# Layer 3: routing in the projection, placing and experts ahead of the attention, combination in the last stage

## The chip, the core and the metric

One core of a Trainium2 chip runs the whole program as one launch. The metric is the device time of a run in microseconds; lower is better. The engines are TensorE (PE), VectorE (DVE), ScalarE (ACT), GpSimd (POOL) and SyncE (SP); each takes its own instructions in order, and they meet at semaphores. Transfers issued by SP, ACT and POOL go on queues of their own and share the core's 16 DMA engines.

## What is computed

Four layers run over x of 4 x 512 tokens with 512 features. Each takes a layer norm and adds an attention part and a feed-forward part to x. Layer 3, cut to what matters:

```python
def layer3(x):                                   # x: (4, 512, 512)
    xn = layernorm(x)
    q, k, v = xn @ wq.T, xn @ wk.T, xn @ wv.T    # 32 heads of 16
    o = softmax(causal(rope(q) @ rope(k).T / 4)) @ v
    attn = o @ wo.T
    scores = softmax(xn @ router_w + router_b) + router_bias     # 16 experts in 4 groups
    idx = top2(masked_to_the_best_2_groups(scores))
    y = sum(scores[e] * ((silu(xn @ ew1[e] + eb1[e]) * (xn @ ew2[e] + eb2[e])) @ ew3[e] + eb3[e]) for e in idx)
    z = (silu(xn @ sw1 + sb1) * (xn @ sw2 + sb2)) @ sw3 + sb3    # shared expert
    return x + attn + y + z
```

The routing, the experts and the shared expert take xn alone and not the attention's output. Layer 2 has the same kind of attention (8 heads of keys) and another feed-forward part.

## The kernel before

`layer3` (L2640) calls six blocks one after the other. Each block is a program per engine, and at its end all engines meet: the next block starts when the last transfer that the block waits for has landed and its semaphores are cleared.

`project` (L1062) goes over four batches of four token tiles of 128. It normalises rows, turns them (XT), and multiplies them by one weight of 512 x 1536 (12 matmuls of 512 columns a tile). VectorE rotates queries and keys out of PSUM (`rotation`), GpSimd combines the halves, TensorE turns them back one tile later (`turn_heads`, at the places of `HEADS_AT`), ScalarE and VectorE split them into two parts (`high`, `low`). The turns use two PSUM banks in the order that `uses` lists, so that each use waits until the one two places before it was read. The rows of the next batch are turned during tiles 2 and 3 (`NEXT_AT`). SP writes out, per batch, xn, the turned rows (`xt_d`), values, queries and keys, in the loop at L1217. V has a single buffer: ScalarE's first eviction of values in a batch waits until the batch before is stored (L1279). The same function serves layer 2.

`Entry` (L979) holds the attention's tables and first operand buffers, so that the first groups can be loaded while the projection still runs: `early` stacks (queries and keys of a group, six transfers each, `load_stacks` L1045) and two values (`load_v` L1057). SP issues these loads at the top of its turn for batch 2 (L1218), as soon as batch 0's stores are done. `early` is 4 in layer 2 and 1 in layer 3. GpSimd fills constant rows of the stacks in `prepare` (L1028).

`attend` (L1481) goes over 32 groups (batch and group of 4 heads) in software pipeline: maxima of scores two groups ahead, scores, exponentials, values one group behind. Stacks have four buffers, values two.

`route` (L1995) loops over the batches: router logits (32 small matmuls in the profile's count), softmax and the two-stage choice of two experts on VectorE, the shared expert (`up` twice, `gated` twice), 16 transposes of the attention's rows, the output projection, transposes of the gates and the bias matmuls, all summed in PSUM and added to x. The result is stored as `base_d`. A batch's loads of x are single-buffered. GpSimd issues the loads of all expert weights (W12, W3, B12, 14 MiB) at its start.

`place` (L2248) turns the choices into slots: 49 blocks of 128 rows, each of one expert, on a chain of small VectorE steps with ranks and tokens by TensorE. `experts` (L2394) gathers the rows of a block by an indirect transfer, turns them, and multiplies them by the block's expert; SP stores the results in `ys_d`. `combine` (L2567) gathers for each token tile the two rows of its experts from `ys_d` (32 indirect transfers by GpSimd), VectorE weighs them by the gates and adds them to `base_d`, and ScalarE's queue stores the output.

## Time and profile before

| | us |
|---|---|
| median of 3 runs | 2437.72 (2435.09 to 2437.86) |
| the profiled execution | 2441.69 |
| its span | 2439.9 |
| layer 3's first instruction | 1327.4 |
| its blocks begin: projection, attention, routing | 1327.4, 1552.0, 1931.4 |
| placing, experts, combination | 2156.8, 2190.1, 2378.9 |

The page lists TensorE as busy for 87% of the span, VectorE for 48%, ScalarE for 29% and GpSimd for 14%. It is an average over blocks with different limits, so each block is to be read by itself. Times in rows are microseconds from the span's start; "x8" behind a matmul counts instructions, and a matmul on 32-bit operands is two of them.

### The profile page before, as it was taken

Reading aid. Unit: us, or ns where it says so; the run is one execution under the profiler, and the core shown is the slowest. Engines: PE = TensorE matmul, PEld = TensorE weight load, DVE = VectorE, ACT = ScalarE, POOL = GpSimd, SP = SyncE. Lnnn points to the kernel's source line nnn. Section 1 sums busy time; section 2 is a strip of 40 time slices with the busy share of each in tenths; the row PEclk is TensorE's granted clock in tenths of the full one; section 3 lists DMA queues with packets and bytes.
Section 4 is the critical chain, followed back from the end, with each engine's and each line's share of the span. In section 5 each row is a group of like instructions: output and inputs, shape, how many; then the busy total and the mean of one; then the engine's idle time right before and its main releaser. Section 6 shows DMA issues by size and latency. Waiting matters only on the chain. (4 is left out here: it accounts for less than half of the span.)

```text
span 2439.9 us, 31629 instructions
## 1 busy us (share of the span) xinstructions
PE 2124.2 (87%) x10117; PEld 1280.7 (52%) x10118; DVE 1167.1 (48%) x3029; ACT 716.1 (29%) x1196; POOL 351.2 (14%) x542
## 2 busy tenths in 40 slices
PE   8999996899587799999597999499999599969990
PEld 3444442455343577777343444277777455446660
DVE  1545545787464576766001443476767222133333
ACT  1111111444122255555100121155555311102220
POOL 1000000223242000000110232100000000014426
PEclk9999998999798799999798999599999889979995
DMA  6011012021376367665432383667667471104448
GB/s 264 0 52 52 0 35 88 37 74 64 119 152 156 70 115 119 117 115 92 155 138 107 135 227 119 140 118 132 126 125 129 127 308 69 69 32 138 146 129 276
DMA packets 147998, 284.55 MB, mean 117 GB/s; under 512 B 57165, under 2 KB 67413, under 8 KB 134774
## 3 DMA queue, kind: packets, MB, share of 16 engines
q1 hardware_dynamic: 130774, 222.11, 36.7%
q0 software_dynamic: 8432, 36.18, 4.7%
q10 hardware_dynamic: 8704, 25.17, 2.9%
q8 instruction: 45, 0.74, 0.1%
q14 instruction: 43, 0.35, 0.1%
HBM read 191.85 MB, written 87.36 MB: 114 GB/s over the span
## 5 line engine op out<-in xcount | busy, mean ns | idle before, releaser
L1647 ACT ACTIVATE g_PT<-g_pS 128x1024 f32<-128x1024 f32 (+1 forms) x192 | 166.0, 882 | 130.2 <-PE g_pS L1763 127.9
L1647 ACT ACTIVATE d_PT<-d_pS 128x1024 f32<-128x1024 f32 (+1 forms) x192 | 166.0, 882 | 129.5 <-PE d_pS L1763 127.3
L1683 DVE CUSTOM_DVE_ANT_0 g_MS<-g_pX,g_MASK 128x512 f32<-128x512 f32 (+1 forms) x256 | 152.5, 623 | 92.8 <-PE g_pX L1745 87.5
L1683 DVE CUSTOM_DVE_ANT_0 d_MS<-d_pX,d_MASK 128x512 f32<-128x512 f32 (+1 forms) x256 | 152.5, 623 | 92.4 <-PE d_pX L1745 87.0
L1745 PE MATMUL g_pX<-g_KS,g_QS 96*128 96x256 f32 (+3 forms) x512 | 162.4, 383 | 30.1 <-DVEq L1675 27.8
L1745 PE MATMUL d_pX<-d_KS,d_QS 96*128 96x256 f32 (+3 forms) x512 | 162.5, 384 | 16.2 <-DVEq L1675 13.9
L1462 PE MATMUL f_pA<-f_W,f_XT 128*128 128x512 f32 x384 | 174.2, 599 | 0.8 <-ACT f_XT L1255 0.8
L1761 PE MATMUL d_pS<-d_QS,d_KS 104*128 104x256 f32 (+3 forms) x512 | 132.5, 338 | 1.0 <-ACT d_PT L1647 0.8
L1761 PE MATMUL g_pS<-g_QS,g_KS 104*128 104x256 f32 (+3 forms) x512 | 132.5, 338 | 1.0 <-ACT g_PT L1647 0.8
L476 PE MATMUL a_pO<-a_MW,a_SG 128*128 128x512 f32 x256 | 119.3, 604 | 0.0
L1745 PEld LDWEIGHTS g_pX<-g_KS,g_QS 96*128 96x128 f32 x512 | 85.4, 197 | 62.5 <-issue 34.1
L1462 PE MATMUL c_pA<-c_W,c_XT 128*128 128x512 f32 (+1 forms) x256 | 97.9, 521 | 20.9 <-ACT c_CX L1290 20.2
L451 PE MATMUL a_pQ<-a_XT,a_WQ 128*128 128x512 f32 x256 | 115.6, 594 | 0.0
L1745 PEld LDWEIGHTS d_pX<-d_KS,d_QS 96*128 96x128 f32 x512 | 85.3, 197 | 50.0 <-issue 21.6
L1462 PEld LDWEIGHTS f_pA<-f_W,f_XT 128*128 128x128 f32 x384 | 70.4, 192 | 73.8 <-issue 73.8
L2542 PE MATMUL j_pU<-m_W,j_XT 128*128 x392 | 99.3, 398 | 3.1 <-issue 3.1
L389 DVE SCALAR_TENSOR_TENSOR a_XR<-a_pO,a_RD,a_XR 128x512 f32<-128x512 f32 x128 | 92.2, 747 | 10.4 <-PE a_pO L476 6.6
L2542 PEld LDWEIGHTS j_pU<-m_W,j_XT 128*128 128x128 f32 x392 | 72.1, 193 | 44.7 <-issue 36.4
L1761 PEld LDWEIGHTS d_pS<-d_QS,d_KS 104*128 104x128 f32 x512 | 90.3, 192 | 7.0 <-ACT d_PT L1647 1.9
L1761 PEld LDWEIGHTS g_pS<-g_QS,g_KS 104*128 104x128 f32 x512 | 90.3, 192 | 7.0 <-ACT g_PT L1647 1.9
L1763 PE MATMUL g_pS<-g_MB,g_identb 128*128 128x128 f32 (+2 forms) x352 | 90.3, 257 | 0.0
L1763 PE MATMUL d_pS<-d_MB,d_identb 128*128 128x128 f32 (+2 forms) x352 | 90.1, 256 | 0.0
(377 smaller groups left out, 3704.8 us busy)
## 6 DMA issues: line engine op xcount, KB each, us to landing
d_QS<-c_q SPq DMA_DIRECT2D x64, 256.0 KB, 4.3
d_KS<-c_k SPq DMA_DIRECT2D x128, 128.0 KB, 5.5
g_QS<-f_q SPq DMA_DIRECT2D x64, 256.0 KB, 4.2
g_KS<-f_k SPq DMA_DIRECT2D x128, 128.0 KB, 5.4
m_W<-in_w POOLq DMA_DIRECT2D x12, 1024.0 KB, 16.4
j_ys<-j_Y SPq DMA_DIRECT2D x48, 256.0 KB, 3.2
f_v<-f_V SPq DMA_DIRECT2D x4, 1088.0 KB, 4.7
g_V<-f_v SPq DMA_DIRECT2D x32, 136.0 KB, 2.7
```

Source lines behind the costliest of these rows:

```text
L389: dve.scalar_tensor_tensor(X[:, t], pO[:, t], RD[:, h % 2, t:t + 1], X[:, t], ALU.mult, ALU.add).then_inc(drained, 1)
L451: ins = pe.matmul(pQ[:, 0], WQ[:, c, h * P:(h + 1) * P], XT[:, c], start=(c == 0), stop=(c == KC - 1))
L476: pe.matmul(pO[:, t], SG[:, h % NSG, t * P:(t + 1) * P], MW[:, h], start=True, stop=True).then_inc(out_psum, 1)
L1462: ins = pe.matmul(pA[:, t % 2, m, 0:width], XT[:, b % 2, c, t * P:(t + 1) * P], W[:, c, at:at + width], start=(c == 0), stop=(c == KC - 1))
L1647: act.activation(PT[i % 2][:, heads[0]:heads[-1] + 1, OFF[j]:OFF[j] + N], scores_of(u), ACT.Exp, scale=SCALE).then_inc(exp_ready, 1)
L1683: dve.tensor_tensor_reduce(MS[:, u, 0:N], maxima_of(i * TOPS, u)[:, 0], MASK[:, S - N:S], 1.0, -BIG, ALU.add, ALU.max, MX[:, t, h:h + 1]). ...
L1745: ins = pe.matmul(out[:, e], QS[i][0:SM - 2 * GH, h, t * P:N], KS[i][0:SM - 2 * GH, h, 0:N], start=(e == 0), stop=not masked)
L1761: pe.matmul(out[:, f], KS[i][:, heads[f], j * P:(j + 1) * P], QS[i][:, heads[f], j * P:S], start=(f == e), stop=False)
L1763: ins = pe.matmul(out[:, e:e + together, 0:P], identb[:], MB[:, 1].unsqueeze(1).to_broadcast([P, together, P]), start=False, stop=True)
L2542: ins = pe.matmul(pU[:, i % 2, 0:2 * P], XT[i % 2][:, c], W12[:, bass.ds(e, 1), c].rearrange("p e m -> p (e m)"), start=(c == 0), stop=(c ...
```

## The change

The routing is computed in layer 3's projection: per batch four matmuls whose 32 output rows lie on four column groups of the array (`strips`), a copy, and four small matmuls that add them up (`logits`), in the first tile; VectorE's steps come in four parts, one behind each tile. Placing and experts then come ahead of the attention. `Experts.load` puts the expert weights on SP's queue in `place`, behind the tables of `place` and of the attention. The first two stacks and values of the attention are loaded at the start of `experts`. `finish3` takes the rest of `route` and all of `combine`: it is unrolled over the batches, has two buffers for most operands, and its first operands (`Final.load`) are loaded by SP three groups before the attention ends. `base_d` is gone, and with it its store and loads. In `project` with an `entry`, which is now only layer 2, the early loads stand behind the stores of batch 1.

```diff
@@ project, SP
-            entry.load_tables(sp)
+            if entry:
+                entry.load_tables(sp)
             for b in range(NB):
-                if b == 2:
+                if entry and b == 2:
                     sp.wait_ge(q_stored, QST)
                     sp.wait_ge(k_stored, KST)
                     sp.wait_ge(v_stored, 16)
-                    for i in range(entry.early):
-                        entry.load_stacks(sp, i, i, 0, i)
-                    for i in range(2):
-                        entry.load_v(sp, i, i)
                 sp.wait_ge(xt_ready, b * KC + KC)
                 sp.dma_start(xt_d[b], XT[:, b % 2]).then_inc(xt_stored, 16)
...
                 if b:
                     store_keys(b - 1)
+                if entry and b == 2:
+                    for i in range(entry.early):
+                        entry.load_stacks(sp, i, i, 0, i)
+                    for i in range(2):
+                        entry.load_v(sp, i, i)
@@ project, TensorE and VectorE
+        ROUTE_AT = {(0, 0, 1): "strips", (0, 2, 1): "logits"}
+            def route_strips(b):
+                released("strips", b, 0)
+                for c in range(KC):
+                    ins = pe.matmul(bank("strips", b, 0)[c * 2 * NE3:(c + 1) * 2 * NE3], WR[:, c], XT[:, b % 2, c],
+                                    start=True, stop=True)
+                ins.then_inc(strip_psum, 1)
+            def route_logits(b):
+                released("logits", b, 0)
+                pe.wait_ge(strip_ready, b + 1)
+                for t in range(NT):
+                    ins = pe.matmul(bank("logits", b, 0)[:, t * NE3:(t + 1) * NE3], LT[:, t * P:(t + 1) * P], RSEL[:],
+                                    start=(t == 0), stop=(t == NT - 1))
+                ins.then_inc(logit_psum, 1)
...
                     rotation(n, 1)
+                    if router and n < NB * NT - 1:
+                        probabilities(b, t)
@@ attend, SP
+                if following and isinstance(n, int) and n == NGR - 3:
+                    following.load(sp)
@@ place
             for buf, src in ((TRI, tri), (KX, kx), (LE, le), (TID, tid)):
                 sp.dma_start(buf[:], src).then_inc(w_in, 16)
+            entry.load_tables(sp)
+            weights.load(sp)
...
             pool.memset(ONES[:], 1.0).then_inc(ones_set, 1)
+            entry.prepare_all(pool)
@@ experts
             sp.dma_start(ident[:], ident_d).then_inc(w_in, 16)
+            for i in range(entry.early):
+                entry.load_stacks(sp, i, i, 0, i)
+            for i in range(2):
+                entry.load_v(sp, i, i)
@@ finish3, TensorE
+            for b in range(NB):
+                pe.wait_ge(xt_loaded[b % 2], 16 * (b // 2 + 1))
+                up(b, 0)
+                pe.wait_ge(o_loaded[b % 2], 16 * (b // 2 + 1))
+                turn_rows(b, 0)
+                turn_rows(b, 1)
+                up(b, 1)
+                turn_rows(b, 2)
+                turn_rows(b, 3)
+                for t in range(NT):
+                    n = b * NT + t
+                    if n >= 2:
+                        pe.wait_ge(y_ready, n - 1)
+                    for c in range(KC):
+                        if t == 0:
+                            pe.wait_ge(ot_ready, b * KC + c + 1)
+                        pe.matmul(pY[:, n % 2], OT[:, b % 2, c, t * P:(t + 1) * P], WO[:, c], start=(c == 0), stop=False)
+                    if t == 0:
+                        turn_gates(b)
+                        pe.wait_ge(h_ready, 2 * b + 2)
...
@@ finish3, GpSimd and VectorE
+            for b in range(NB):
+                if b >= 2:
+                    pool.wait_ge(weighed, (b - 1) * NT * TOPK)
+                    carry_wait(pool, HOLD, b - 1)
+                for t in range(NT):
+                    for k in range(TOPK):
+                        n = b * NT + t
+                        pool.indirect_dma_start(Y[:, b % 2, t, k], None, ys_d,
+                                                bass.IndirectOffsetOnAxis(ap=SLOT[:, k, n:n + 1], axis=0)
+                                                ).then_inc(gathered[b % 2], 16)
...
+            for b in range(NB):
+                gates(b)
+                gated(b, 0)
+                dve.wait_ge(x_loaded[b % 2], 16 * (b // 2 + 1))
+                for t in range(2):
+                    chosen(b, t)
+                gated(b, 1)
+                for t in range(2, NT):
+                    chosen(b, t)
...
@@ layer3
-        entry = Entry(ctx, nc, "g_", nk, scratch, (ident_d, mask_q, mask_k, pick_d), 1)
-        project(nc, "f_", nk, x_in, scratch, entry, wqkv, cos_d, sin_d, ident_d, xn_d=xn_d)
-        attend(nc, "g_", nk, entry, o_d)
...
-        route(nc, (W12, W3, B12, GATES, CHOSEN), x_in, xt_d, o_d, base_d, wo, wr, rb, rbias, ws, eb3, w12, w3,
-              b12, ident_d)
-        place(nc, (GATES, CHOSEN), (SLOT, GATE, TOKEN, EXPERT), tri, le, kx, tid)
-        experts(nc, (W12, W3, B12), (TOKEN, EXPERT), xn_d, ys_d, ident_d)
-        combine(nc, (SLOT, GATE), base_d, ys_d, x_out)
+        project(nc, "f_", nk, x_in, scratch, wqkv, cos_d, sin_d, ident_d, xn_d=xn_d,
+                router=(wr, rsel, rb, rbias, GATES, CHOSEN))
+        entry = Entry(ctx, nc, "g_", nk, scratch, (ident_d, mask_q, mask_k, pick_d), 2)
+        with ExitStack() as inner:
+            weights = Experts(inner, nc, w12, w3, b12)
+            place(nc, (GATES, CHOSEN), (SLOT, GATE, TOKEN, EXPERT), tri, le, kx, tid, entry, weights)
+            experts(nc, weights, (TOKEN, EXPERT), xn_d, ys_d, ident_d, entry)
+        final = Final(ctx, nc, x_in, xt_d, wo, ws, eb3, ident_d)
+        attend(nc, "g_", nk, entry, o_d, following=final)
+        finish3(nc, final, (GATES, SLOT, GATE), o_d, ys_d, x_out)
```

## Rows read from the trace of the kernel before

**Rows 1.** Stretches: length, busy us (instructions) per engine, clock, DMA share, GB/s.
```profile
1327.40:1552.00 224.60, 191.06 (x576) 93.89 (x576) 81.49 (x148) 38.05 (x64) 56.01 (x77) 0.91 0.58 174
1552.00:1931.40 379.40, 363.69 (x2752) 270.43 (x2752) 250.45 (x739) 200.27 (x256) 9.27 (x4) 0.95 0.63 114
1931.40:2156.80 225.40, 195.56 (x560) 102.68 (x560) 41.26 (x212) 29.10 (x64) 7.64 (x18) 0.86 0.40 153
2156.80:2190.10 33.30, 20.81 (x98) 20.00 (x98) 19.59 (x34) 0.00 (x0) 7.15 (x4) 0.60 0.03 9
2378.90:2439.90 61.00, 0.00 (x0) 0.00 (x0) 24.10 (x32) 0.00 (x0) 42.49 (x81) 0.50 0.83 276
```

**Rows 2.** Projection's matmuls as a stretch; then, timeline (start, us, engine), the attention's end.
```profile
1343.50:1530.00 186.50, 186.45 (x560) 90.98 (x560) 75.27 (x133) 34.77 (x59) 52.95 (x73) 0.99 0.52 155
...
1918.90 2.35 PE L1783 MATMUL g_pV<-g_PT,g_V 128*17 128x512 f32 x32
1921.17 0.50 PE L1761 MATMUL g_pS<-g_QS,g_KS 104*128 104x256 f32 x2
```

**Rows 3.** Timeline, one batch of the routing block on TensorE; one stretch in it.
```profile
2101.38 6.14 PE L2211 MATMUL h_pT<-h_WR,h_XT 128*128 128x16 f32 x32 [1.24 <-DVE h_X L2192]
2107.36 9.71 PE L2204 MATMUL h_pH<-h_XT,h_WS 128*128 128x512 f32 x16
...
2116.91 1.04 PE L2223 MATMUL h_pT<-h_ident,h_O 128*128 128x128 f32 x8
...
2119.32 7.03 PE L2204 MATMUL h_pH<-h_XT,h_WS 128*128 128x512 f32 x16
...
2126.18 13.90 PE L2230 MATMUL h_pY<-h_WO,h_OT 128*128 128x512 f32 x32
...
2147.23 3.60 PE L2242 MATMUL h_pY<-h_EB,h_GTT 96*128 96x512 f32 x8
...
2107.40:2110.00 2.60, 2.60 (x4) 1.12 (x5) 0.99 (x5) 1.71 (x9) 0.00 (x0) 0.50 0.92 344
```

**Rows 4.** Transfers by issue (last column: us to landing); the chain that ended last.
```profile
k_Y<-j_ys,k_IX POOLq DMA_INDIRECT x32, 4.9
...
2435.94 0.75 DVE k_B L2625
```

**Rows 5.** Timeline of layer 2's projection: transfers, first loads, and who waited.
```profile
708.32 0.81 SPq L1048 DMA_DIRECT2D d_QS<-c_q  x2
711.14 0.28 ACT L1284 ACTIVATE c_V<-c_pA 128x128 f32<-128x128 f32 x1 [1.18 <-DVE c_ROT L1354]
720.87 0.43 SPq L1212 DMA_DIRECT2D c_v<-c_V  x1
741.91 0.28 ACT L1284 ACTIVATE c_V<-c_pA 128x128 f32<-128x128 f32 x1 [25.81 <-DMA c_v<-c_V]
742.62 2.04 PE L1462 MATMUL c_pA<-c_W,c_XT 128*128 128x512 f32 x2 [20.16 <-ACT c_CX L1290]
760.45 0.38 SPq L1212 DMA_DIRECT2D c_v<-c_V  x1
773.60 2.31 SPq L1207 DMA_DIRECT2D c_k<-c_LO  x1
785.00 0.38 SPq L1212 DMA_DIRECT2D c_v<-c_V  x1
```

**Rows 6.** Stretch of the routing block while the expert weights come in.
```profile
1970.00:1980.00 10.00, 10.00 (x24) 4.37 (x23) 2.51 (x19) 1.97 (x2) 0.00 (x0) 1.00 1.02 422
```

**Rows 7.** Timeline: GpSimd's first product in placing; TensorE's first transpose in the experts.
```profile
2171.58 3.43 POOL L2314 TENSOR_TENSOR i_ATBLK<-i_ATBLK,i_TID 128x800 f32<-128x800 f32 x1 [14.59 <-DVE i_ATBLK L2369]
2194.51 1.08 PE L2535 MATMUL j_pT<-j_ident,j_X 128*128 128x128 f32 x4 [5.49 <-DMA j_X<-f_xn,j_IX]
```

**Rows 8.** Timeline, end of the attention: SP's fourth last store; the last values.
```profile
1906.61 0.55 SPq L1550 DMA_DIRECT2D f_o<-g_AO  x1
1923.23 2.35 PE L1783 MATMUL g_pV<-g_PT,g_V 128*17 128x512 f32 x32
```

More of the change, by code:

```diff
@@ L1043, in prepare, with prepare_all @@
                 self.set_key_rows(pool, i)
+    def prepare_all(self, pool):
+        for n in range(1, NT + 2 * self.early):
+            self.prepare(pool, n)
     def load_stacks(self, sp, i, G, one, g):
@@ L1275, in _ @@
                             high(at, c)
-                        else:
+                        elif kind == "x":
                             features(at, c)
+                        elif kind == "strips":
+                            strips(at)
                     if b and t == 0:
@@ L1428, in released @@
                         pe.wait_ge(xt_ready, b * KC + c + 1)
+                    elif kind == "strips":
+                        pe.wait_ge(strip_ready, b + 1)
+                    elif kind == "logits":
+                        pe.wait_ge(route_step, b * ROUTE + 1)
                     else:
@@ L1467, in _ @@
                                 turn_next(b + 1, NEXT_AT[t, m, c])
+                            if router and (t, m, c) in ROUTE_AT:
+                                (route_strips if ROUTE_AT[t, m, c] == "strips" else route_logits)(b)
                         ins.then_inc(qkv_psum, 1)
@@ L2034, in route @@
-        GT = sb("GT", [P, NT, GC])
-        GTT = sb("GTT", [GC, S])
-        A = sb("A", [P, S])
-        H = sb("H", [P, 2, S])
-        HOLD = sb("HOLD", [P, 1])
-        pH = ps("pH", [P, 2, S])
+        y_v = x_out.rearrange("b (t p) d -> b t p d", p=P)
+        ident, WO, EB3, WS = final.ident, final.WO, final.EB3, final.WS
+        X, XT = final.X, final.XT
+        X.append(sb("X1", [P, NT, D]))
+        XT.append(sb("XT1", [P, KC, S]))
+        O = [sb(f"O{i}", [P, NT, D]) for i in range(2)]
@@ new lines, in _, with up, released @@
+            pe.wait_ge(w_in, 64)
+            def up(b, s):
+                if b:
+                    pe.wait_ge(h_ready, 2 * b + s - 1)
+                for w in range(2):
+                    for c in range(KC):
+                        at = (w * KC + c) * P
+                        ins = pe.matmul(pH[:, s, w], WS[:, s, at:at + P], XT[b % 2][:, c], start=(c == 0),
+                                        stop=(c == KC - 1))
+                ins.then_inc(h_psum, 1)
+            def released(u):
+                if u >= 2:
+                    b, c = (u - 2) // NU, (u - 2) % NU
+                    if c < KC:
+                        pe.wait_ge(ot_ready, b * KC + c + 1)
+                    else:
+                        pe.wait_ge(gtt_ready, b + 1)
@@ L2239, in _, with turn_rows, turn_gates @@
+            def turn_rows(b, c):
+                u = b * NU + c
+                released(u)
+                for t in range(NT):
+                    ins = pe.transpose(pT[:, u % 2, t * P:(t + 1) * P], O[b % 2][:, t, c * P:(c + 1) * P], ident[:])
+                ins.then_inc(turn_psum, 1)
+            def turn_gates(b):
+                u = b * NU + KC
+                released(u)
                 pe.wait_ge(gt_ready, b + 1)
                 for t in range(NT):
-                    pe.matmul(pY[:, t], GTT[:, t * P:(t + 1) * P], EB3[:], start=False,
+                    ins = pe.transpose(pT[0:GC, u % 2, t * P:(t + 1) * P], GT[:, t], ident[:])
+                ins.then_inc(turn_psum, 1)
@@ L2243, in _, with place @@
                               stop=True).then_inc(y_psum, 1)
-                pe.wait_ge(y_ready, b * NT + NT)
-def place(nc, keep, places, tri, le, kx, tid):
+def place(nc, keep, places, tri, le, kx, tid, entry, weights):
     GATES, CHOSEN = keep
@@ L2391, in carry_wait, with experts @@
     pool.tensor_tensor(hold[:, at:at + 1], hold[:, 0:1], hold[:, 0:1], ALU.add)
-def experts(nc, keep, places, xn_d, ys_d, ident_d):
-    W12, W3, B12 = keep
+def experts(nc, weights, places, xn_d, ys_d, ident_d, entry):
+    W12, W3, B12 = weights.W12, weights.W3, weights.B12
     TOKEN, EXPERT = places
@@ L2445, in _ @@
                 sp.sem_inc(stored[i], 16)
+            for i in range(entry.early):
+                entry.load_stacks(sp, i, i, 0, i)
+            for i in range(2):
+                entry.load_v(sp, i, i)
             with sp.Fori(0, NBLK // UN) as r:
```

509 lines of the change are left out of this document (246 added, 263 removed).

## The prediction

> **What bounds the kernel now.** I read the stretches of layer 3 first, one per block of code, because the chain of waits on the page only covers the last 61 us. In each stretch the reader should look at TensorE's share, its granted clock and what fills the rest [rows 1]. The projection is TensorE throughout: 186.45 of the 186.5 us between its first and last matmul [rows 2], and then 22 us of stores before the next block. The attention is TensorE too. The routing block (225.4 us) is TensorE with holes, at a mean clock of 0.86. Placing (33.3 us) is a chain of small VectorE steps. The experts, between placing and the combination (2378.9 - 2190.1 = 188.8 us), are a chain through three engines that repeats. The combination (61.0 us) has no TensorE at all: GpSimd issues 32 gathers of rows, and everything else follows them. Last I read one batch of the routing block step by step [rows 3] and one hole in layer 2's projection [rows 5].
>
> **The change part by part.** All sums are made against the profiled span, 2439.9 us; its time was 2441.69, and the median of the runs is 2437.72.
>
> *The last stage.* Routing and combination together take 225.4 + 61.0 = 286.4 us [rows 1], and one block replaces both. What its TensorE has to do per batch is read from [rows 3]. From 2119.32 to 2147.23 + 3.60 = 2150.83 lie the second up-projection, the output projection, the gate transposes, the shared down-projection and the bias matmuls, all of which stay: 31.5 us. To these come the first up-projection at the pace of the second (2126.18 - 2119.32 = 6.9) and 16 transposes of attention rows (eight took 1.04, so some 2). Sum 40.4, taken as 40.2 because the last instruction's own end is counted once; four batches 160.8. The old batch took 49.5 us up to there (from 2101.38) and a wait for the last sum. The difference is what the batch loses: 6 us of logits and a first up-projection of 9.71 instead of 7.03 right after them. In the window of its start the clock is 0.50, the 1.2 GHz level; in the unbroken stretch of [rows 6] it is 1.00, 2.4 GHz. So the up-projections go at the fast level once no logits stand ahead of them. Only the first one, behind the idle end of the attention, pays the 2.7 us. The old block also began with a wait for weights; the new one finds weights, rows and turned rows of batch 0 loaded, and only the attention's output is fetched, which lands while the first up-projection runs.
>
> What runs beside it: the gathers. 32 took 61.0 us, so 1.9 us each at most, and land in 4.9 [rows 4]. Batch 0 has its eight after 15.3 + 4.9 = 20.2 us. VectorE then weighs two tiles (four steps of 0.75, [rows 4]) before the second half of the shared expert: 24 us. TensorE needs that at 0.2 + 9.7 + 1.0 + 6.9 + 1.0 + 3.5 + 0.4 = 22.7 us. So 1.3 us is exposed once; later batches are fetched a whole batch ahead. The end is one addition (0.69), one store and the block's end: in the old end 3.2 us lie between the last VectorE step and the end of the span. Together 0.2 + 2.7 + 160.8 + 1.3 + 0.9 + 3.2 = 169, taken as **170 us**. Bounds: 166 (gathers hidden) and 182 (each batch waits 3 us for its gathers). Gain 116.4.
>
> *Routing in the projection.* Four matmuls per batch make strips of 32 rows on four column groups of the array, and four small ones add them up. The nearest row for the strips is the attention's values: 32 instructions on four such groups take 2.35 us at a mean of 320 columns [rows 2], so eight of 512 take 2.35 x 8/32 x 512/320 = 0.94 us. If they don't run side by side they cost what eight full ones do, 3.6 [rows 3]. Logits: 32 instructions took 6.14 us, so eight take 1.5; at the pace of transposes (eight in 1.04) 1.0. TensorE has no idle time there, so all of it counts: 4 x (0.94 + 1.54) = **10 us**, bounds 8 and, with the strips in a row and a slow stretch of 2.7 us behind each batch's logits, 31. I take the near end, as 1.5 us of logits is a quarter of the old stretch. The Trainium skill (TensorEngine Tiling (Array Packing), section Key Properties) says that changing the tiling mode drains TensorE, which speaks against strips between full matmuls. In the trace the next full matmul after the values starts at 1921.17, before the modelled end of the values at 1921.25 [rows 2], so no drain can be seen; by that rule the sum would be longer by eight drains, which no row prices.
>
> VectorE gets some 5 us of routing per batch (its 41.26 us in the routing block [rows 1] are 10.3 a batch, of which seven full-width steps of about 0.75 are not routing). It is busy 75.27 of 186.5 us in the projection [rows 2], so 6.9 us idle per tile of 186.5/16 = 11.7 us, and the parts are spread over four tiles. Hidden; without that cover 20 us. ScalarE (34.77 busy) has four short exponentials more per batch, and they stand ahead only of the next tile's evictions. Early loads and GpSimd's row copies leave this projection, which had no stall from them.
>
> *Placing and experts.* These are 33.3 + 188.8 us [rows 1]. New on SP's queue, behind placing's own four tables: four tables for the attention and 14 MiB of expert weights; before, the weights came under the routing block on GpSimd's queue. At 422 GB/s [rows 6], 14.7 MB take 34.8 us. They start some 5 us after the block, so they land at +41. The identity for the experts' transposes is issued after them on the same queue. Before, the first transpose ran at 2194.51 - 2156.78 = +37.7 [rows 7]; now about +42.5, hence **+5 us**. On GpSimd, seven more copies stand ahead of its products in placing, which begin at +14.8 [rows 7]: the tables at about +6, four row copies (the four at the attention's start are 9.27 us of GpSimd, [rows 1]) and three small ones end at about +17, 2 us late. That delay lies under the weights. The experts' queue then carries two stacks ahead of the stores of rows. Bounds: 0 (weights land in time) and 17 (half of layer 2's 28 us of early loads, below, plus 3, in front of the first stores). The weights' row is the nearest, so +5.
>
> *Attention.* At its start TensorE waits for VectorE, which sets one stack's rows in both versions, so the two stacks loaded earlier gain nothing. At its end 5.0 MB for the last stage are queued behind the fourth last store. That store goes at 1906.61 and the last group's values are needed at 1923.23 [rows 8]; 5.0 MB at the rate of [rows 6] take 11.9 us from 1908 on, and the values are queued behind them: near 1922. **+1 us**, bounds -1 and 6.
>
> *Layer 2.* The early loads go from ahead of batch 1's stores to behind them. Today SP issues them from 708.32 on, the V store of batch 1 follows at 720.87, ScalarE can't overwrite V until 741.91, and TensorE stands 20.16 us [rows 5]. Counting back the 1 MiB store and the V store, the loads hold the transfers for about 28 us. Behind batch 1's stores they start later: batch 2's V store is issued at 760.45 and the last of its stores ends its issue at 773.60 + 2.31, 15.5 us on, so in batch 1 (V ready at 711.14) that is 727; the transfers then begin at about 729 and end at about 757. The V store of batch 2 is the next one behind them. A tile takes (785.00 - 760.45)/4 = 6.14 us, and a batch with the next one's transposes (16 of 0.13 us) some 26.5; V of batch 2's last tile is ready at 737.6 and lands at about 762. TensorE, two tiles ahead, stops at 749.9. So the wait moves by one batch and is 14 us instead of 20: **-7 us**. Bounds: +2 (as long as now) and -22 (no wait, no slow clock after it). The Trainium skill (DMA: Bandwidth & Descriptors, section Queues, rings and completion order) says that each transfer engine takes a queue's descriptors in ring order; the 21 us of that V store agree. If a store could pass the loads, the sum would be shorter by 15 us.
>
> Sum: 1327.4 - 7 + (224.6 + 10) + (222.1 + 5) + (379.4 + 1) + 170 = 2332.5 us of span, 107.4 less; from the median, 2437.7 - 107.4 = **2330 us**.
>
> **The rivals.**
> A. *The wait in layer 2 disappears* and the weights land in time. For it: batch 2 has most of its 26 us for the loads. Against it: 28 us of loads with 13 us of stores ahead. 2330 - 15 - 5 = 2310. Chance 0.12.
> B. *The cover is thinner than the rows say*: strips in a row, a slow clock behind the logits (+21), stacks ahead of the experts' first stores (+12), gathers late in the last stage (+12). For it: the logits in the old block do leave the clock at its lower level. Against it: all three have a near row that says less. About half of it comes: 2330 + 22 = 2352, at most 2375. Chance 0.25.
> C. *Routing doesn't leave the path*, it only changes place: weights and placing now have no cover, so if they waited for each other (weights issued only when placing is done) the 34.8 us would be exposed: 2330 + 30 = 2360. Against it: SP has nothing to wait for ahead of them. Chance 0.04.
> D. *Slower*: VectorE's routing parts stand in program order ahead of the next tile's rotation, which frees the projection's PSUM buffers. If each part waits for something that TensorE or ScalarE only does a tile later, every tile waits for the next one and doubles: 16 x 11.7 = 187 us, 2517. It decides once a part holds VectorE for over 6.9 us of idle time plus 107.4/16 = 6.7 us. Against it: logits are issued in the same tile, exponentials a tile ahead. Chance 0.02.
>
> **How the numbers follow.** My forecast has 0.57, A 0.12, B 0.25, C 0.04, D 0.02. The time is 2330. The range, 2307 to 2362, takes in A, the bounds of the last stage and most of B and C. The kernel's runs differ by 0.1%, and some 0.2% (5 us) is what can be told from no change. All cases but D are far on one side: faster 0.97, same 0.01, slower 0.02.
>
> **What would show it.** In the new profile: a last stage of about 170 us at a clock of 1.00 after its first microseconds, batches 40 us apart; the projection's tiles 2.5 us longer in the first of each batch; the first expert transpose 42 us after placing begins, with TensorE waiting for a transfer; in layer 2 one wait of about 14 us, in batch 3 instead of batch 2. I am wrong if the last stage's batches are over 44 us apart, if layer 3's projection grows by more than 20 us, or if VectorE shows long waits for exponentials in it.

## The result, and the profile after

The changed kernel takes 2346.03 us (median of four runs, 2343.71 to 2347.89) against 2437.68 for the kernel before, measured beside it: a ratio of 0.9626, 95% interval 0.9609 to 0.9643. The forecast was 2330, the range 2307 to 2362: inside, 16 us slower than forecast. The profiled execution took 2347.42 us, its span 2345.6.

The stretches of layer 3's blocks after the change (length; busy us and instructions of TensorE, its weight loads, VectorE, ScalarE, GpSimd; granted clock; DMA share; GB/s). The first, the second and the fourth answer to projection, placing and attention in [rows 1]:

```profile
1325.40:1556.00 230.60, 197.00 (x640) 96.90 (x640) 106.60 (x324) 45.05 (x100) 51.16 (x72) 0.93 0.51 162
1556.00:1593.50 37.50, 21.94 (x98) 21.13 (x98) 22.62 (x34) 0.00 (x0) 16.17 (x11) 0.55 0.93 369
1593.50:1794.20 200.70, 176.32 (x736) 116.98 (x736) 63.81 (x146) 54.29 (x148) 74.01 (x199) 0.94 0.53 149
1794.20:2177.60 383.40, 365.52 (x2752) 271.83 (x2752) 250.42 (x739) 201.56 (x257) 4.65 (x2) 0.95 0.65 123
2177.60:2345.60 168.00, 162.79 (x432) 75.81 (x432) 40.12 (x60) 16.96 (x29) 31.91 (x37) 0.98 0.39 138
```

The fifth, the new last stage, stands in place of routing (225.4) and combination (61.0): 118.4 us less. Layer 2 gained too, and the other parts gave some back:

| part | forecast, us | measured, us |
|---|---|---|
| layers 0 and 1, not touched | 0 | +2.5 |
| layer 2 | -7 | -4.5 |
| projection of layer 3 | +10 | +6.0 |
| placing and experts | +5 | +4.2 and +11.9 |
| attention of layer 3 | +1 | +4.0 |
| last stage for routing and combination | -116.4 | -118.4 |
| sum | -107.4 | -94.3 |

The 2.5 us of the first line belong to the execution: layer 2's first statistics step lies at 646.3 before and at 648.8 after, and between 640.6 and 649.6 in all the executions profiled here, in code that no kernel changes. So 13.1 of the 16 us stand in the table; the rest is that the profiled executions lie 4.0 us (before) and 1.4 us (after) above their medians.

*Layer 2*, the timeline (start, us, engine) that answers to [rows 5]: the values' store of batch 2, ScalarE's eviction behind it, TensorE behind that.

```profile
745.47 0.43 SPq L1259 DMA_DIRECT2D c_v<-c_V  x1
765.08 0.28 ACT L1347 ACTIVATE c_V<-c_pA 128x128 f32<-128x128 f32 x1 [18.76 <-DMA c_v<-c_V]
765.80 4.50 PE L1611 MATMUL c_pA<-c_W,c_XT 128*128 128x512 f32 x5 [13.11 <-ACT c_CX L1353]
```

The wait has moved from batch 2 to batch 3 and is 13.11 us instead of 20.16. The store lands 3.7 us after the last of the early loads issued ahead of it (761.3 to 765.1); batch 1's, with no load ahead, landed 3.6 us after its issue.

*Projection of layer 3*, TensorE's timeline, the first tile of batch 0: strips, the tile's matmuls, logits.

```profile
1343.08 1.06 PE L1582 MATMUL f_pT<-f_XT,f_WR 128*32 128x512 f32 x8
1344.08 7.13 PE L1611 MATMUL f_pA<-f_W,f_XT 128*128 128x512 f32 x16
1351.05 0.96 PE L1590 MATMUL f_pT<-f_RSEL,f_LT 128*128 128x16 f32 x8
1351.86 0.68 PE L1611 MATMUL f_pA<-f_W,f_XT 128*128 128x512 f32 x1
```

From start to start the strips take 1.00 us and the logits 0.81. The stretch between the projection's first and last matmul (it answers to [rows 2]):

```profile
1341.20:1533.00 191.80, 191.80 (x617) 93.24 (x618) 98.47 (x289) 41.06 (x93) 48.01 (x67) 1.00 0.45 142
```

TensorE is never idle in it, and VectorE, with the routing's parts, is busy for half of it.

*Placing and the start of the experts*. First VectorE's steps in placing and GpSimd's first product (it answers to [rows 7]), then SP's and GpSimd's issues and TensorE's first transposes.

```profile
1567.94 1.22 DVE L2499 SCALAR_TENSOR_TENSOR i_OWN<-l_CHOSEN,i_ALL 128x256 f32<-128x256 f32 x1
1569.65 1.30 DVE L2501 TENSOR_SCALAR i_SF<-i_SF 128x16 f32<-128x16 f32 x1
1570.98 2.18 POOL L1025 CAST g_KS<-g_PICK 40x2048 fp32r<-40x2048 f32 x1
1571.90 1.30 DVE L2505 TENSOR_SCALAR i_BLK<-i_SF 128x32 f32<-128x32 f32 x1
1575.06 3.41 POOL L2455 TENSOR_TENSOR i_ATBLK<-i_ATBLK,i_TID 128x800 f32<-128x800 f32 x1 [1.90 <-DVE i_ATBLK L2510]
...
1593.54 0.33 SPq L2584 DMA_DIRECT2D j_ident<-in_ident  x1
1594.04 0.79 SPq L1052 DMA_DIRECT2D g_QS<-f_q  x2
1594.43 1.21 POOL L2607 DMA_INDIRECT j_X<-f_xn,j_IX  x1 [0.28 <-issue]
1607.98 1.09 PE L2681 MATMUL j_pT<-j_ident,j_X 128*128 128x128 f32 x4 [15.50 <-DMA j_X<-f_xn,j_IX]
```

The first transpose runs 52 us after placing begins, not 42.5, and waits for a gather of rows. Stretches of this time, columns as above:

```profile
1590.00:1594.00 4.00, 2.48 (x12) 2.31 (x11) 0.21 (x1) 0.00 (x0) 0.31 (x3) 0.50 1.02 426
1594.00:1598.00 4.00, 0.00 (x0) 0.00 (x0) 0.00 (x0) 0.00 (x0) 3.22 (x9) 0.50 1.09 394
1598.00:1602.00 4.00, 0.00 (x0) 0.00 (x0) 0.00 (x0) 0.00 (x0) 2.47 (x5) 0.50 1.03 129
```

The transfers issued from 1593.5 to 1607 (the last column: median us from issue to landing):

```profile
g_KS<-f_k SPq DMA_DIRECT2D x8, 128.0 KB, 17.3
j_ident<-in_ident SPq DMA_DIRECT2D x1, 64.0 KB, 9.6
j_X<-f_xn,j_IX POOLq DMA_INDIRECT x4, 14.1
```

The weights' 400 GB/s end near 1598, 42 us after placing begins (forecast: 41). Then the DMA engines stay full at 129 GB/s: the attention's stacks. The identity issued just ahead of them lands after 9.6 us, at 1603.1, and the four gathers issued among them in 14.1 us.

*End of the attention and the last stage*, timeline: the last of the last stage's loads, the maxima's transfer on ScalarE's queue, TensorE's wait for it, then the up-projections of three batches.

```profile
2151.44 0.55 SPq L2171 DMA_DIRECT2D h_X<-x  x1
2151.91 0.70 ACTq L1783 DMA_DIRECT2D g_QS<-g_MR  x1
2159.74 0.80 PE L1914 MATMUL g_pS<-g_QS,g_KS 104*128 104x512 f32 x1 [3.15 <-DMA g_QS<-g_MR]
2177.83 9.76 PE L2330 MATMUL h_pH<-h_XT,h_WS 128*128 128x512 f32 x16 [4.27 <-PEq L39]
2188.30 7.03 PE L2330 MATMUL h_pH<-h_XT,h_WS 128*128 128x512 f32 x16
2220.54 7.03 PE L2330 MATMUL h_pH<-h_XT,h_WS 128*128 128x512 f32 x16
2260.51 7.03 PE L2330 MATMUL h_pH<-h_XT,h_WS 128*128 128x512 f32 x16
```

One up-projection is slow, the first; batches 1 and 2 are 39.97 us apart; but for the block's start (4.27) TensorE waits for nothing, the gathers least.

### The profile page after: what moved, and what is told of

Same layout as the page of the kernel before. It is cut to its first block and busy times, and to the rows that moved or that the text cites. A ratio compares the mean times of both kernels' runs of the same rounds, so it can differ in the third digit from the quotient of the medians.

```text
span 2345.6 us, 30978 instructions
## 1 busy us (share of the span) xinstructions
PE 2102.6 (90%) x10053; PEld 1258.8 (54%) x10054; DVE 1169.9 (50%) x3021; ACT 713.5 (30%) x1199; POOL 331.6 (14%) x483
## 5 line engine op out<-in xcount | busy, mean ns | idle before, releaser
L1611 PE MATMUL c_pA<-c_W,c_XT 128*128 128x512 f32 (+1 forms) x256 | 98.1, 522 | 13.9 <-ACT c_CX L1353 13.1
L1898 PEld LDWEIGHTS g_pX<-g_KS,g_QS 96*128 96x128 f32 x512 | 85.2, 197 | 45.7 <-issue 17.3
```

What stands on the lines that cost most here:

```text
L1611: ins = pe.matmul(pA[:, t % 2, m, 0:width], XT[:, b % 2, c, t * P:(t + 1) * P], W[:, c, at:at + width], start=(c == 0), stop=(c == KC - 1))
L1898: ins = pe.matmul(out[:, e], QS[i][0:SM - 2 * GH, h, t * P:N], KS[i][0:SM - 2 * GH, h, 0:N], start=(e == 0), stop=not masked)
```

## The experiments

The theory after the comparison: the missing 13 us of gain are transfers that share the DMA engines with loads issued just ahead of them on another queue (the experts' first gathers, the attention's maxima), and small steps of VectorE beside GpSimd's copies. The rivals stand with each run. Since executions differ by up to 9 us in layers 0 and 1 (640.6 to 649.6), stage lengths from each profile decide beside the medians (us; "first transpose" and "placing to attention" are counted from the start of placing, the latter to the attention's first matmul; attention from there to the last stage's first transfer; layer 2 from its first statistics step to its attention's first matmul). The runs were made in three groups, beside which the kernel before took 2443.39 us (late stacks, split stacks, loads spread, these three), 2439.56 (changed again, layer 2 alone, late copies, four edits) and 2439.78 (strips in a row, small matmuls, five edits); a ratio is to the one beside it:

| kernel | median | ratio to before (95%) | layer 2 | projection of layer 3 | first transpose | placing to attention | attention | last stage |
|---|---|---|---|---|---|---|---|---|
| before | 2437.68 | | 157.3 | 224.6 | | | | |
| changed | 2346.03 | 0.9626 (0.9609 to 0.9643) | 151.5 | 230.6 | 51.9 | 244.2 | 377.4 | 168.0 |
| changed, again | 2345.81 | 0.9615 (0.9596 to 0.9634) | 151.5 | 233.1 | 51.3 | 244.5 | 378.8 | 167.0 |
| late stacks | 2343.17 | 0.9593 (0.9562 to 0.9625) | 151.8 | 232.9 | 43.9 | 238.8 | 384.6 | 167.7 |
| split stacks in layer 2 | 2330.77 | 0.9541 (0.9525 to 0.9557) | 138.6 | 233.3 | 50.5 | 242.3 | 377.9 | 167.0 |
| last loads spread | 2339.89 | 0.9580 (0.9564 to 0.9597) | 151.7 | 231.0 | 51.2 | 244.3 | 371.9 | 167.2 |
| these three | 2320.00 | 0.9486 (0.9467 to 0.9504) | 136.6 | 233.0 | 44.0 | 239.1 | 371.3 | 167.0 |
| late copies | 2343.62 | 0.9603 (0.9582 to 0.9624) | 152.3 | 233.2 | 49.3 | 240.9 | 378.9 | 166.8 |
| strips in a row | 2354.16 | 0.9646 (0.9627 to 0.9664) | 151.5 | 244.4 | 51.4 | 243.5 | 378.5 | 167.0 |
| extra small matmuls | 2370.97 | 0.9720 (0.9703 to 0.9737) | 152.2 | 232.9 | 51.2 | 244.0 | 379.0 | 193.2 |
| four edits | 2317.89 | 0.9491 (0.9473 to 0.9509) | 136.6 | 233.0 | 44.9 | 234.9 | 371.8 | 166.5 |
| five edits | 2314.12 | 0.9482 (0.9466 to 0.9497) | 136.3 | 233.3 | 43.8 | 232.8 | 372.7 | 167.1 |

**The changed kernel again**

> The changed kernel, unedited, once more: it tells how far the chip and the execution move the time by themselves. If the kernel before takes 2443 us here, as in the first four experiments, the changed kernel should take 0.9626 of that, 2352 us; if the differences between the chips touch only the kernel before, 2346 us.

2345.81 us, beside 2439.56 for the kernel before. So the changed kernel repeats. What it would have taken where the kernel before took 2443.39, in the first group, this run doesn't tell, since the kernel before took 2439.56 here: those medians are compared with 2346 only roughly, and the stages decide.

**Late stacks**

```diff
-            for i in range(entry.early):
-                entry.load_stacks(sp, i, i, 0, i)
-            for i in range(2):
-                entry.load_v(sp, i, i)
             with sp.Fori(0, NBLK // UN) as r:
...
+            for i in range(entry.early):
+                entry.load_stacks(sp, i, i, 0, i)
+            for i in range(2):
+                entry.load_v(sp, i, i)
```

> The changed kernel with one move: the attention's early stacks and values of layer 3 are issued behind the experts' stores of Y instead of at the start of the experts' block. Theory (the first gathers of expert rows share the DMA engines with these 5 MB and with the last of the weights): the first expert transpose comes about 43 us after placing begins, as the kernel before had at 37.7 plus the late weights, instead of 52; placing and experts together become 9 us shorter at their start and give 2 to 3 us back at their end, where SP now issues 14 transfers before the block can close, so 6 to 7 us in all, about 2339.5. Rival (the weights' own tail sets the first transpose): it stays at about 52 and the time is 2346 to 2349.

(The stacks and values are 2320 KB by the sizes of the transfers, 4 x 256 + 8 x 128 + 2 x 136, not 5 MB.) TensorE's timeline of this kernel, the first transposes of the experts and the first matmul of the attention; the identity and the first gathers by issue; a stretch 36 us into the attention:

```profile
1595.73 1.94 PE L2681 MATMUL j_pT<-j_ident,j_X 128*128 128x128 f32 x8 [7.74 <-DMA j_X<-f_xn,j_IX]
...
1790.63 1.19 PE L1898 MATMUL g_pX<-g_KS,g_QS 96*128 96x512 f32 x2 [15.37 <-DVEq L1828]
```

```profile
j_ident<-in_ident SPq DMA_DIRECT2D x1, 64.0 KB, 6.2
j_X<-f_xn,j_IX POOLq DMA_INDIRECT x6, 4.0
```

```profile
1826.60:1830.60 4.00, 4.00 (x14) 3.00 (x15) 1.40 (x4) 1.46 (x3) 0.00 (x0) 0.51 0.99 193
```

The first transpose comes at 43.9 instead of 51.9, the gathers land in 4.0 us instead of 14.1, the identity in 6.2 instead of 9.6: the stacks cost 8 us there, and the weights' tail as the cause falls. The price at the other end was 5 us, not 2 to 3: TensorE stands 15.37 us before the attention, where it stood 10.41. Net 5.4 us up to the attention's first matmul. In this execution the attention then gave 7.2 us back: its clock was granted at 0.50, the 1.2 GHz level, for 40 us from its first matmul on, where the changed kernel had it so for some 24. The runs lie between 2337.65 and 2353.02, so the total gain is not settled.

**Split stacks in layer 2**

```diff
-                if entry and b == 2:
-                    for i in range(entry.early):
+                if entry and b >= 2:
+                    for i in range(2 * (b - 2), 2 * (b - 1)):
                         entry.load_stacks(sp, i, i, 0, i)
+                if entry and b == 3:
                     for i in range(2):
                         entry.load_v(sp, i, i)
```

> The changed kernel with layer 2's early loads cut in two: stacks 0 and 1 stand behind batch 1's stores, stacks 2 and 3 and the values behind batch 2's. Theory (V's store waits in its turn on SP's queue behind all that was issued ahead of it): a store of V that stands behind half of the bytes lands before VectorE needs the tile again, the 13 us that TensorE waits in batch 3 for ScalarE's values shrink to at most 3, and the time falls by 10 to 13 us, to about 2334. Rival (V's store is slow for its own sake, or the second half is as bad as the whole): the wait stays between 8 and 13 us, moved or not, and the time changes by less than 4 us.

Timeline of this kernel, values' store of batch 2 and ScalarE's eviction behind it:

```profile
740.86 0.41 SPq L1259 DMA_DIRECT2D c_v<-c_V  x1
750.36 0.28 ACT L1348 ACTIVATE c_V<-c_pA 128x128 f32<-128x128 f32 x1 [4.86 <-DMA c_v<-c_V]
```

The store lands 9.5 us after its issue instead of 19.6; TensorE's wait is gone, and layer 2's stretch is 12.9 us shorter. It landed 3.9 us after the last of the loads ahead of it (746.4), as it did 3.7 us after them in the changed kernel: what stands ahead of it on SP's queue set its time.

**Layer 2 alone, on the kernel before**

`early` issues the stacks and values that stood in the loop taken out; layer 3 calls it where they stood.

```diff
-                    for i in range(entry.early):
...
+                if b == 2 and tag == "c_":
+                    early()
```

> The kernel before with nothing but layer 2's early loads moved behind batch 1's stores; layer 3 stays as it was. Theory (the stall for V moves from batch 2 to batch 3 and shrinks from 20 to 13 us, whatever layer 3 does): 4 to 6 us less than the kernel before, a ratio of 0.998. Rival (what layer 2 gains is given back before layer 3 begins, or the gain in the changed kernel came from elsewhere): within 1.5 us of the kernel before.

2435.11 against 2439.56 us, ratio 0.9979 (0.9969 to 0.9988). The stretch is 151.6 us instead of 157.3, and the wait of 13.1 us stands in batch 3 here too. So 5.7 us of the gain are layer 2's, whatever layer 3 does.

**The last stage's loads spread**

```diff
-                if following and isinstance(n, int) and n == NGR - 3:
-                    following.load(sp)
+                if following and isinstance(n, int):
+                    following.load(sp, n - (NGR - 4))
...
+    def load(self, sp, step):
+        if step == 0:
```

> The changed kernel with the last stage's loads spread over three turns of the attention's last groups (weights in two parts, then the rows) instead of all in one turn. Theory (the maxima's transfer of 2151.9, which TensorE awaits 3.15 us, shares the engines with the load of the weights that SP issued just ahead): the wait is gone or under 1 us, the matmuls behind it run at the full clock, and the time falls by 3 to 4 us, to about 2342.5. Rival (that transfer would have been late anyway): the wait stays at about 3 us and the time at 2346.

Ten microseconds of the attention's end, first in the changed kernel, then in this one:

```profile
2160.00:2170.00 10.00, 10.00 (x67) 6.73 (x71) 0.68 (x2) 5.35 (x7) 0.00 (x0) 0.69 0.60 214
```

```profile
2151.00:2161.00 10.00, 9.34 (x82) 6.60 (x84) 1.32 (x4) 7.20 (x9) 0.00 (x0) 1.00 0.70 235
```

No wait of TensorE for that transfer is left, the clock stays at 1.00, 2.4 GHz, where it had fallen to a mean of 0.69 behind the wait, and the attention is 5.5 us shorter: the stall's 3.15 us had a tail of about 2 at the lower level.

**The three together**

> The changed kernel with three edits at once: layer 3's early stacks behind the experts' stores, layer 2's early loads in two parts, the last stage's loads over three turns. If the three stalls lie in different stretches and each edit does what its theory says, the gains add: 6.5 + 11.5 + 3.5 = 21.5 us, to about 2324.5. Rival (a stall removed in one stretch comes back later in the same layer, as 2 of the 6 us that layer 2 gained did): about 12 to 15 us, 2331 to 2334.

2320.00 us, 26 less than the changed kernel's 2346, and 26 less too from layer 2's first statistics step to the end of the span. Layer 2 gains 14.9 (11.5 in the sum), the way to the attention 5.2 (6.5), the attention 6.1 (3.5): the gains add, and nothing comes back. Here too TensorE stands 15.4 us before the attention, but the clock is back at its upper level after some 23 us.

**Late copies**

```diff
             pool.memset(ONES[:], 1.0).then_inc(ones_set, 1)
-            entry.prepare_all(pool)
             pool.wait_ge(w_in, 64)
             for k in range(TOPK):
...
+            entry.prepare_all(pool)
```

> The changed kernel with GpSimd's preparation of the attention's tables and stacks issued behind its two products in placing instead of ahead of them. Theory (three small steps of VectorE took 1.22 to 1.30 us instead of 0.42 and 0.17 while GpSimd copied, 3.1 us in all, on placing's chain of steps): they fall back, and placing takes about 34.4 us instead of 37.5; the copies end near +36, just ahead of the block's end, so 3 us less in all, about 2343. Rival (the steps were slow for another reason, as the transfers at 351 GB/s): placing stays at 37.5 and the time is the same; if the copies outlast the tokens, it is 1 to 3 us more.

The same VectorE steps in this kernel, and one that now lies beside the copies:

```profile
1568.95 0.42 DVE L2499 SCALAR_TENSOR_TENSOR i_OWN<-l_CHOSEN,i_ALL 128x256 f32<-128x256 f32 x1
1569.87 0.17 DVE L2501 TENSOR_SCALAR i_SF<-i_SF 128x16 f32<-128x16 f32 x1
1570.99 0.18 DVE L2505 TENSOR_SCALAR i_BLK<-i_SF 128x32 f32<-128x32 f32 x1
...
1584.46 1.92 DVE L2521 CAST l_EXPERT<-i_EF 1x50 int32<-1x50 f32 x1
1606.60 1.76 PE L2681 MATMUL j_pT<-j_ident,j_X 128*128 128x128 f32 x7 [16.15 <-DMA j_ident<-in_ident]
```

The slowness goes where the copies go, so they are its cause. The Trainium skill (Perfetto Trace Analysis, section Optimizing Scalar/DVE Operations) says that GpSimd and VectorE share a read port of SBUF, so that moving work between them might not help; these rows agree, 0.17 us against 1.30. Placing is 35.4 us instead of 37.5, not 34.4: VectorE's later steps now carry part of the delay. The first transpose comes 2 us earlier too; here it waits for the identity, which stands ahead of the stacks on SP's queue and yet lands 13.9 us after its issue (9.3 in the version with four edits below, where the stacks come later). So the stacks hold up not the gathers alone. The attention's first matmul comes 3 us earlier; the median, 2343.62 us, is 2 less, though the intervals of the ratios overlap.

**Strips in a row**

```diff
-                    ins = pe.matmul(bank("strips", b, 0)[c * 2 * NE3:(c + 1) * 2 * NE3], WR[:, c], XT[:, b % 2, c],
-                                    start=True, stop=True)
+                    ins = pe.matmul(bank("strips", b, 0)[0:2 * NE3], WR[:, c], XT[:, b % 2, c],
+                                    start=(c == 0), stop=(c == KC - 1))
```

> The changed kernel with the four strips of a batch accumulated one after the other on one column group instead of side by side on four. Theory (the four groups work side by side, eight instructions of 512 columns in 1.06 us): in a row they take what eight instructions of 512 columns take, some 3.6 us, so layer 3's projection grows by 4 x 2.6 = 10 us, from 231 to 233 to 241 to 243, and the time to about 2356. Rival (1.06 us is only the modelled end, and the array works on one group after another in both): the projection and the time stay.

TensorE's timeline, batch 1 of this kernel:

```profile
1388.57 3.62 PE L1582 MATMUL f_pT<-f_XT,f_WR 128*32 128x512 f32 x8
1392.12 1.98 PE L1611 MATMUL f_pA<-f_W,f_XT 128*128 128x512 f32 x4
```

3.62 us instead of 1.06, and the projection 244.4 us, 11.3 more than in the repeated run. (The copy and the logits take 32 rows here instead of 128; the logits' eight instructions take 1.06 us instead of 0.96.) The four groups do work side by side, 2.6 us per batch, as the price of the strips had assumed.

**Extra small matmuls**

```diff
                     pe.wait_ge(h_ready, 2 * b + s - 1)
+                if s == 0:
+                    for t in range(NT):
+                        for c in range(KC):
+                            pe.matmul(pH[:, 0, 0, t * NE3:(t + 1) * NE3], XT[b % 2][:, c, t * P:(t + 1) * P],
+                                      WS[:, 0, c * NE3:(c + 1) * NE3], start=(c == 0), stop=(c == KC - 1))
```

> The changed kernel with extra work: 32 instructions of small matmuls (16 columns, as the old logits; their sums are overwritten and not used) ahead of each batch's first up-projection in the last stage. Theory (the last stage got shorter by the logits' 6 us and by the 2.7 us that the up-projection right behind them lost at half the clock): four batches pay 8.7 us each, less the part of the first that is slow anyway; the stage takes 168 + 24 + 8 = 200 us and the up-projections behind the extra matmuls 9.7 us. Rival (the clock in the old block fell for another reason, as its waits for VectorE and transfers): up-projections of 7.0 us in batches 1 to 3, the stage 192 us. Second rival (the extra matmuls hide in waits of the stage): 168 to 175 us.

TensorE's timeline, batches 1 and 2 of the last stage; then the stretch of the first of these up-projections (clock: third number from the end), and the stretch of the logits of [rows 3] in the kernel before:

```profile
2223.76 4.29 PE L2330 MATMUL h_pH<-h_WS,h_XT 128*128 128x16 f32 x32
2227.90 9.83 PE L2335 MATMUL h_pH<-h_XT,h_WS 128*128 128x512 f32 x16
2270.67 3.64 PE L2330 MATMUL h_pH<-h_WS,h_XT 128*128 128x16 f32 x32
2274.16 8.81 PE L2335 MATMUL h_pH<-h_XT,h_WS 128*128 128x512 f32 x16
...
2227.90:2237.80 9.90, 9.90 (x20) 4.36 (x21) 0.00 (x0) 0.03 (x1) 0.00 (x0) 0.72 0.82 314
...
2101.40:2107.30 5.90, 5.90 (x32) 5.90 (x33) 0.00 (x0) 0.00 (x0) 0.00 (x0) 0.58 0.63 191
```

Behind 32 small matmuls, and nothing else, the up-projection takes 9.83 and 8.81 us instead of 7.03: the lower clock (a mean of 0.72 over the first of them) does come from them. The matmuls themselves take about 4 us where TensorE was busy before, not the 6.14 of [rows 3]: those stood behind a wait and went at a mean clock of 0.58. The stage grows by 26.2 us against the repeated run of the changed kernel. By its total, 193.2 us, it lies at the rival's 192 and not at the theory's 200; the slow up-projections decide for the theory's mechanism, with a smaller first term.

**Four edits**

The three edits and the late copies, with the stacks not at the end of the experts but one transfer behind each of the first stores:

```diff
+            parts = entry.parts(sp)
+            for n in range(4 * UN):
+                sp.wait_ge(y_ready, n + 3)
+                sp.dma_start(ys_v[n:n + 1].rearrange("k p d -> (k p) d"), Y[n % 2][:]).then_inc(stored[n % 2], 16)
+                if n < len(parts):
+                    parts[n]()
+            with sp.Fori(4, NBLK // UN) as r:
```

> The changed kernel with four edits: layer 2's early loads in two parts, the last stage's loads over three turns, GpSimd's preparation behind its products in placing, and the early stacks and values of layer 3 issued one transfer at a time, each behind one of the experts' first fourteen stores. Against the version with three edits, the last should keep the 8 us at the experts' start without the 5 us that TensorE waits longer at the attention's start (15.4 instead of 10.4), and the preparation 3 us more: about 8 us less than it, 2312. Rival (transfers of stacks between the stores delay the next gathers or stores, and every block of the experts' first fourteen grows by 0.5 us or more): no gain from the spreading, 2317 to 2324.

The 5 us at the attention's start are saved and no block of the experts pays for them: from the first transpose to the attention's first matmul it is 190.0 us, 195.0 with the stacks at the end. But the copies' 2 us vanish (the first transpose, at 44.9, waits for an identity queued behind the weights), so placing to attention gains 4.1 instead of 8. The intervals overlap those of the three edits: the totals cannot be told apart.

**Five edits**

```diff
-        ident = sb("ident", [P, P])
+        ident = entry.ident
...
-            pe.wait_ge(w_in, 16)
+            pe.wait_ge(entry.c_in, 64)
```

> The version with four edits and one more: the experts' transposes take the identity that the attention's tables have already brought ahead of the expert weights, instead of one issued behind the weights. Theory (the first transpose waited for that identity, 11.5 us, until the weights ahead of it on SP's queue had landed, 45 us after placing begins, while the gathered rows were there): it comes at 41 to 42, and as the first multiplication by the weights still waits for them, the gain is the transposes' own 2 us up to 4 us, about 2315. Rival (the rows themselves land no earlier than the weights): the wait has the gather's name, and the time is that of the version with four edits, 2318.

TensorE's first work in the experts, four edits and then five:

```profile
1588.29 1.97 PE L2707 MATMUL j_pT<-j_ident,j_X 128*128 128x128 f32 x8 [11.54 <-DMA j_ident<-in_ident]
```

```profile
1584.08 1.94 PE L2706 MATMUL j_pT<-g_ident,j_X 128*128 128x128 f32 x8 [10.40 <-DMA j_X<-f_xn,j_IX]
```

Mostly the rival: the wait has the gather's name now and ends 43.8 us after placing begins, 1.1 us earlier; the rows are no sooner there, as the weights still fill the engines. At 2314.12 us it has the lowest median, ratio 0.9482 (0.9466 to 0.9497), 1.4% under the changed kernel; from the version with four edits the intervals do not part it.

## Why the forecast held in its range, and which step failed

In part it held because misses of both signs met: the last stage and the projection came 6.0 us better than forecast, placing with the experts, the attention and layer 2 16.6 us worse. At 2346 the time lies nearer to rival B's 2352 than to the forecast's 2330.

**Placing and experts: the step that failed.** "The weights' row is the nearest, so +5" measured +16.1, so 11.1 us were missed. The weights did land near +42, where 41 were worked out. But the prediction let the next thing be the identity behind them, and had the early stacks only in its outer bound and in rival B, "in front of the first stores". It was not stores that they met first: issued within 6 us of the first gathers, they held the engines while the identity and the gathers came in, which landed in 9.6 and 14.1 us. The run with late stacks prices this at 8 us. Of the 11.1 us, 9.4 lie ahead of the first transpose (51.9 for 42.5), so the stacks are most of it. Another 1.8 lie between that transpose and the block's end (186.2 us, before 184.4); what they are stays open.

The step "That delay lies under the weights" missed its reason too: GpSimd's copies were costed as GpSimd's own delay, and the loss was VectorE's, three steps of 1.2 to 1.3 us that lengthen placing by 3.1. (The other 1.1 of its 4.2 us is VectorE's wait for TensorE's ranks, 3.98 us for 2.84.) In the changed kernel 2 us of it reach the first transpose, because the gathers, like the stacks, are issued only once placing has ended. They are part of the 9.4 and not added to it: with late stacks, and the copies where they were, the first transpose came at 43.9, and in the version with four edits, with the copies moved, at 44.9, so there the weights did hide the delay.

**The attention** (+1, measured +4.0) was right that 5.0 MB ahead of a transfer matter and named the wrong transfer. The values behind them on SP's own queue were in time. The maxima, on ScalarE's queue, were not, and the lower clock behind that wait doubled the price. The bound of 6 held it. The Trainium skill (DMA: Bandwidth & Descriptors, section Queues, rings and completion order) says that each transfer engine takes turns, packet by packet, between the queues that have work for it. That agrees with both: another queue is no way past a large load, but neither does it wait for the load's end. The maxima came after 7.8 us, where the turned rows issued ahead of them on SP's queue took 12.9; the gathers after 14.1, where the stacks' keys took 17.3.

**Layer 2** (-7): the wait moved by one batch, to 13.11 us where 14 were worked out, and the stretch shrank by 5.8. Rival A fell in the changed kernel; with the loads split its first half, the wait gone, came true, and the store's landing 3.7 and 3.9 us behind the loads ahead of it is the ring order that the prediction assumed. Between layer 2's stretch and layer 3's start another 1.3 us went back in the profiled execution.

**The projection** (+10, measured +6.0, and 6.4 to 8.7 in the other executions without an edit there): strips 1.00 us where 0.94 were worked out; logits 0.81 where a quarter of 6.14 was taken. The extra small matmuls show why: without a wait ahead of them 32 take 3.64 us, a quarter of which is 0.91, and the 6.14 us had been read at a mean clock of 0.58. No slow stretch followed the logits, whose neighbours are full matmuls (the clock's mean is 1.00 over the stretch), and no drain shows at the change of tiling: the next full matmul starts at 1344.08, ahead of the strips' modelled end at 1344.14. By estimate at most some 0.1 us is left for one: the strips' 1.00 us, less a quarter of the 3.49 that eight of the sixteen full ones behind them take. VectorE's parts hid: rival D has no wait to show.

**The last stage** (170, measured 168.0): batches 39.97 apart for 40.2, the first up-projection 9.76 for 9.7, and the 1.3 us for gathers did not occur. That the lower clock belonged to the logits, read from one stretch, is what the extra small matmuls bear out.

**The rivals.** B came with one of its four mechanisms, stacks ahead of the experts' first work, at 8 us where it had 12; strips in a row, a slow clock behind the logits and late gathers did not. C did not occur: SP issued the weights with nothing to wait for.

## What to carry to other kernels

In this kernel an early load was free only where nothing late shared the DMA engines with it. Look for the small transfers (gathers, maxima, a single-buffered store) issued within the load's own duration, on any queue, and put the load behind them, in pieces. When a long block is replaced, cost the stages whose cover it was by what they start with, not by the largest thing they move. A stall of TensorE can cost the slow stretch behind it besides its length (here 5.5 us for 3.15), and copies on GpSimd can cost VectorE's short steps beside them.

## What the runs showed of the hardware that was not expected

- The stacks' loads, with the first gathers among them, held the engines at a share of 1.03 while moving 129 GB/s; the weights moved 426 at a share of 1.02. Bytes alone did not tell how long such a load occupies the engines.
- After the pause before the attention, the clock stayed at the lower level for 23 to 26 us from the attention's first matmul in twelve of the thirteen executions profiled here, and for 40 us in one (late stacks). A pause of 15.4 us was followed by 23 us in one kernel and by 40 in another, so its length alone does not decide; what does stayed open.
- Layers 0 and 1, the same in every kernel, ended between 640.6 and 649.6 us. Medians of four runs that differ by under 4 us tell little here; the stretches do.
